# A graph kernel whose look-up results travel as extra columns of gathered rows

**Profiler page.** One profiled execution on the slowest core, in us unless ns is written; L12 is line 12 of the kernel. 1 busy time (PEld: TensorE's weight loads), 2 busy tenths in 40 slices (PEclk: granted clock), 3 DMA queues, 4 the chain that ended last, 5 costly groups with the idle time before them and its releaser, 6 DMA issues. The chain is left out here.

```text
span 4988.1 us, 78672 instructions
## 1 busy us (share of the span) xinstructions
PE 3773.1 (76%) x17758; PEld 2877.5 (58%) x17758; DVE 2430.8 (49%) x10556; ACT 1917.5 (38%) x5298; POOL 2961.6 (59%) x2962
## 2 busy tenths in 40 slices
PE   3746667724776775666337999888889889999998
PEld 2112256623665654555214777666667678888887
DVE  4957810002444444444435777766667633433433
ACT  0024434411332331222002777677667723333332
POOL 0777767776654556777303777655455456666665
PEclk9988989967998997777657999999999999999999
DMA  3018878824886884554323999899878733333332
GB/s 121 1 24 232 238 229 280 286 89 140 245 243 187 252 239 118 150 145 136 98 83 123 306 297 300 266 280 279 253 224 255 228 104 115 115 112 116 114 114 87
DMA packets 653341, 901.03 MB, mean 181 GB/s; under 512 B 136536, under 2 KB 527341, under 8 KB 653002
## 3 DMA queue, kind: packets, MB, share of 16 engines
q1 hardware_dynamic: 526762, 677.10, 42.7%
q0 software_dynamic: 126272, 220.52, 17.0%
HBM read 595.48 MB, written 348.67 MB: 189 GB/s over the span
## 5 line engine op out<-in xcount | busy, mean ns | idle before, releaser
L1753 PE MATMUL h_pz<-l1w,h_xT 128*128 128x256 f32 x3136 | 723.6, 384 | 1.5 <-issue 1.5
L1052 PE MATMUL a_ps<-a_xs,a_mw 128*128 128x257 f32 x1176 | 449.6, 469 | 314.5 <-DVE a_mw L920 192.7
L1753 PEld LDWEIGHTS h_pz<-l1w,h_xT 128*128 128x128 f32 x3136 | 580.9, 190 | 85.8 <-issue 1.9
L766 PEld LDWEIGHTS a_pg<-a_ty 128*128 128x128 f32 x2352 | 487.7, 210 | 98.9 <-ACT a_ty L894 4.4
L766 PE MATMUL a_pg<-a_ty 128*128 128x260 f32 (+1 forms) x2352 | 538.1, 356 | 3.2 <-ACT a_ty L894 3.2
L829 POOL DMA_INDIRECT a_xs<-l_rows,idx x392 | 396.7, 1012 | 212.1 <-PE a_ps L1052 95.9
L1616 POOL DMA_INDIRECT h_xs<-hop,idxh x392 | 396.1, 1010 | 213.0 <-PE h_ps L1772 134.3
L1052 PEld LDWEIGHTS a_ps<-a_xs,a_mw 128*128 128x128 f32 x1176 | 199.3, 213 | 405.7 <-DVE a_mw L920 266.9
L894 ACT ACTIVATE a_ty<-a_ty,dinv2rep 128x257 f32<-128x257 f32 x392 | 200.2, 511 | 595.8 <-DVE a_ty L931 351.2
L1329 PE MATMUL z_pz<-hmap,z_xT 128*128 128x256 f32 x1568 | 412.6, 386 | 0.0
L1543 PE MATMUL n_pz<-l1w,n_zT 128*128 128x256 f32 x1568 | 406.2, 382 | 0.0
(11 more groups left out here) (434 smaller groups left out, 8473.8 us busy)
## 6 DMA issues: line engine op xcount, KB each, us to landing
l_rows<-g_xm SPq DMA_DIRECT2D x98, 552.0 KB
l_rows<-a_ty SPq DMA_DIRECT2D x392, 138.0 KB
z_hin<-l_rows SPq DMA_DIRECT2D x98, 552.0 KB
a_xd<-l_rows SPq DMA_DIRECT2D x392, 128.5 KB
g_xin<-in_x SPq DMA_DIRECT2D x98, 512.0 KB
z_xin<-in_x SPq DMA_DIRECT2D x98, 512.0 KB
z_rows<-z_o SPq DMA_DIRECT2D x98, 512.0 KB
n_zin<-z_rows SPq DMA_DIRECT2D x392, 128.0 KB
```

Source lines behind the costliest of these rows:

```text
L766: last = pe.matmul(pg[k][:, P * k:XW], t[:, P * k:P * k + P], y[:, P * k:XW], start=False, stop=False)
L1052: pe.matmul(ps[u % RING][:, 0:W1], mw[:, u % RING, :], xs[:, r, 0:W1], start=True, stop=True).then_inc(ps_ready, 1)
L1753: last = pe.matmul(pz[u % 2][:], xT[:, r, c, :], kept_w[c // 2][:, c % 2, :], start=(c == 0), stop=(c == 7))
```

**Starting point.**

- time, median of 3: 4990.42 us (4984.73 to 4999.56)
- profiled execution: its own time, its span: 4989.94 us, 4988.1 us
- mean granted TensorE clock: 0.91
- busy: PE, DVE, ACT, POOL: 76%, 49%, 38%, 59%
- DMA: 901.03 MB, mean 181 GB/s

**Computes.**

```python
# first layer: three graph convolutions, each with a batch norm
src, dst, norm = gcn_norm(edge_index)      # self loops added; norm = deg^-1/2[src] * deg^-1/2[dst]
for W, b, g, be in ((W1, b1, g1, be1), (W2, b2, g2, be2), (W3, b3, g3, be3)):
    h = h @ W
    h = segment_sum(h[src] * norm[:, None], dst) + b
    h = (h - mean(h, 0)) * rsqrt(var(h, 0) + EPS) * g + be
x = layernorm(x + h)
# second layer: three sparse hops, then one combination
hops = [x]
for _ in range(3):
    hops.append(segment_sum(edge_val[:, None] * hops[-1][edge_col], edge_row))
x = layernorm(x + sum(hops[k] @ weight[:, :, k] for k in range(4)))
```

**Patch.**

- Node rows (`l_rows`) get two more columns, slot and degree factor (278 in all), written from the table that the gram stage loads. The rows of z get four more columns, which hold the slot after the sort. Both look-ups (196 indirect transfers each) and the second table's scatter and initialization are gone; the first aggregation pass and the first hop copy the values out of the rows that they gather. The first pass now gathers from the node rows, no longer from x.
- The slot after the sort is computed from the counts and bases of the ranking stage, whose keys are split in another way (row is bits 2 to 8 of the node, column is bits 9 and up with bits 0 and 1). Its one-hot operations read a 16-bit iota.
- Of the own-row tiles 70 stay in the ranking stage, written from its tile 130 on; 126 are in the gram stage, two per group. Of the record scatters 130 are in the gram stage and 66 in the second aggregation pass, one on every second tile.
- The gram stage loads whole rows from a copy of x that already has the constant columns, uses four buffers for them, and masks into a second tile for the left side of the product.

```diff
-XH = XW + 16
+SC = XW + 16
+DC = SC + 1
+XH = DC + 1
+ZW = F + 4
...
-OWN_FROM = 44
+OWN_FROM = 130
+OWN_RANK = 70
+REC_GRAM = 130
...
-        zrow = dram("z_rows", (NPAD, F))
+        zrow = dram("z_rows", (NPAD, ZW))
...
-        class LookUp:
-
-            def __init__(self, name, table_):
-                self.table = table_
-                self.looked = sem(f"{name}_looked")
-
-            def begin(self, pool):
-                self.top = pool.to_reg(NPAD - 1)
-
-            def pool(self, pool, u):
-                pool.indirect_dma_start(edge[:, u, :], None, self.table, bass.IndirectOffsetOnAxis(ap=other[:, u:u + 1], axis=0),
-                                        bounds_check=self.top, oob_is_err=False).then_inc(self.looked, 16)
-
-            def found(self, dve):
-                dve.wait_ge(self.looked, 16 * ET)
-
-        def run_beside(pool, guest):
+            def end(self, pool, n=ET):
+                pool.wait_ge(self.put, 16 * n)
+
+        def run_beside(pool, guest, a=0, b=ET):
...
-                            if own_rows and u > OWN_FROM:
-                                for x in range((u - 1 - OWN_FROM) * ET // (ET - 1 - OWN_FROM), (u - OWN_FROM) * ET // (ET - 1 - OWN_FROM)):
-                                    keep_own(x)
+                            if own_rows and u >= OWN_FROM and u - OWN_FROM < OWN_RANK:
+                                keep_own(u - OWN_FROM)
                             if u >= RING:
                                 sp.wait_ge(inrank, u - RING + 1)
                             sp.dma_start(rowb[:, u % RING, :], key_rows[u:u + 1, :].to_broadcast((P, P))).then_inc(row_in[u % RING], 16)
                         if own_rows:
+                            for u in range(ET - OWN_FROM, OWN_RANK):
+                                keep_own(u)
                             for r in range(R7):
-                                sp.wait_ge(own_put[r], 16 * (ET // R7))
+                                sp.wait_ge(own_put[r], 16 * (OWN_RANK // R7))
...
-                        link(v.tensor_scalar(ti[:], key[:], 127, None, ALU.bitwise_and))
-                        link(v.tensor_copy(hi[:], ti[:]))
-                        link(v.tensor_scalar(ti[:], key[:], 7, None, ALU.arith_shift_right))
+                        link(v.tensor_scalar(iotab[:], iota[:], -LO / 2.0, None, ALU.add))
+                        link(v.tensor_scalar(ti[:], key[:], 2, None, ALU.arith_shift_right))
+                        link(v.tensor_scalar(tk[:], ti[:], 127, None, ALU.bitwise_and))
+                        link(v.tensor_copy(hi[:], tk[:]))
+                        link(v.tensor_scalar(tk[:], key[:], 3, None, ALU.bitwise_and))
+                        link(v.tensor_copy(tf[:], tk[:]))
+                        link(v.tensor_scalar(ti[:], key[:], 9, None, ALU.arith_shift_right))
                         link(v.tensor_copy(lo[:], ti[:]))
+                        link(v.tensor_scalar(lo[:], lo[:], 4.0, -LO / 2.0, ALU.mult, ALU.add))
+                        link(v.tensor_tensor(lo[:], lo[:], tf[:], ALU.add))
                         dve.sem_inc(based, 1)
 
                         def hot(u, r, ready):
-                            v.tensor_scalar(ohl[:, r, :], iota[:], lo[:, bass.ds(u, 1)], None, ALU.is_equal).then_inc(ready, 1)
-                            v.tensor_scalar(ohh[:, r, :], iota[:, 0:P], hi[:, bass.ds(u, 1)], None, ALU.is_equal).then_inc(ready, 1)
+                            v.tensor_scalar(ohl[:, r, :], iotab[:], lo[:, bass.ds(u, 1)], None, ALU.is_equal).then_inc(ready, 1)
+                            v.tensor_scalar(ohh[:, r, :], iotab[:, LO // 2:LO // 2 + P], hi[:, bass.ds(u, 1)], None, ALU.is_equal).then_inc(ready, 1)
...
+                            for u in range(OWN_RANK):
...
-                xin = c2.enter_context(nc.sbuf_tensor("g_xin", [P, 2, 4, F], F32))
-                xm = c2.enter_context(nc.sbuf_tensor("g_xm", [P, 2, 4, XH], F32))
-                zero = c2.enter_context(nc.sbuf_tensor("g_zero", [P, XW], F32))
+                def tmp(x, shape, dt=F32):
+                    return c2.enter_context(nc.sbuf_tensor(f"g_{x}", shape, dt))
+                xr, xm = tmp("xr", [P, B, 4, XH]), tmp("xm", [P, 2, 4, F])
+                zero, tfull = tmp("zero", [P, XW]), tmp("tfull", [P, NT, 2])
+                xo = tmp("xo", [P, R7, F])
+                ti, t0, t1 = tmp("ti", [P, NT], I32), tmp("t0", [P, NT]), tmp("t1", [P, NT])
...
-                        def step(i, at):
-                            for b in range(2):
-                                g = 2 * i + b
-                                if at != 0:
-                                    sp.wait_ge(masked, 4 * (g - 1))
-                                sp.dma_start(xin[:, b].rearrange("p q f -> p (q f)"), xg[bass.ds(g, 1), :, :].rearrange("a p f -> (a p) f")).then_inc(x_in[b], 16)
-                                if not (at == 0 and b == 0):
-                                    store(g - 1, 1 - b)
-
-                        def store(g, b):
-                            sp.wait_ge(masked, 4 * (g + 1))
-                            sp.wait_ge(sided, g + 1)
-                            sp.wait_ge(ones_in, 32)
-                            sp.dma_start(hg[bass.ds(g, 1), :, :].rearrange("a p f -> (a p) f"), xm[:, b].rearrange("p q f -> p (q f)")).then_inc(stored[b], 16)
-                        loop(sp, step)
-                        store(GROUPS - 1, 1)
-                        for b in range(2):
-                            sp.wait_ge(stored[b], 16 * GI)
+                        def store(g):
+                            sp.wait_ge(cols_in, g + 1)
+                            sp.dma_start(hg[g], xr[:, g % B].rearrange(free)).then_inc(stored[g % B], 16)
+
+                        def keep_own(u):
+                            sp.wait_ge(own_got[u % R7], 16 * (u // R7) + 16)
+                            sp.dma_start(own[OWN_RANK + u], xo[:, u % R7, :]).then_inc(own_put[u % R7], 16)
+
+                        kept = 0
+                        for g in range(GROUPS):
+                            if g >= B:
+                                sp.wait_ge(used, g - B + 1)
+                                sp.wait_ge(stored[g % B], 16 * (g // B))
+                            sp.dma_start(xr[:, g % B].rearrange(free), xg[g]).then_inc(x_in[g % B], 16)
+                            if g >= 2:
+                                store(g - 2)
+                            while kept < ET - OWN_RANK and kept < 2 * g - 4:
+                                keep_own(kept)
+                                kept += 1
+                        store(GROUPS - 2)
+                        store(GROUPS - 1)
+                        for u in range(kept, ET - OWN_RANK):
+                            keep_own(u)
+                        for b in range(B):
+                            sp.wait_ge(stored[b], 16 * len(range(b, GROUPS, B)))
+                        for r in range(R7):
+                            sp.wait_ge(own_put[r], 16 * ((ET - OWN_RANK) // R7))
 
                     @block.gpsimd
                     def _(pool):
-                        run_beside(pool, guest)
-                        run_beside(pool, records)
-                        records.end(pool)
+                        node_top = pool.to_reg(NPAD - 1)
+                        for u in range(ET - OWN_RANK):
+                            if u >= R7:
+                                pool.wait_ge(own_put[u % R7], 16 * (u // R7))
+                            pool.indirect_dma_start(xo[:, u % R7, :], None, d["x"], bass.IndirectOffsetOnAxis(ap=dstJ[:, OWN_RANK + u:OWN_RANK + u + 1], axis=0),
+                                                    bounds_check=node_top, oob_is_err=False).then_inc(own_got[u % R7], 16)
+                        run_beside(pool, records, 0, REC_GRAM)
...
+                        for g in range(GROUPS):
+                            act.wait_ge(x_in[g % B], 16 * (g // B) + 16)
+                            if g >= 2:
+                                act.wait_ge(used, g - 1)
+                            for q in range(4):
+                                nc.scalar.activation(xm[:, g % 2, q, :], xr[:, g % B, q, 0:F], ACT.Copy, scale=nonU[:, 4 * g + q:4 * g + q + 1]).then_inc(masked, 1)
...
+                        for g in range(GROUPS):
+                            dve.wait_ge(x_in[g % B], 16 * (g // B) + 16)
+                            v.tensor_copy(xr[:, g % B, :, SC:XH], tfull[:, 4 * g:4 * g + 4, :]).then_inc(cols_in, 1)
...
+                        link(v.tensor_copy(ti[:], sbase[:]))
+                        link(v.tensor_scalar(ti[:], ti[:], 127, None, ALU.bitwise_and))
+                        link(v.tensor_copy(t0[:], ti[:]))
+                        link(v.tensor_tensor(t1[:], t0[:], sbase[:], ALU.subtract))
+                        link(v.scalar_tensor_tensor(t0[:], t0[:], float(NPAD + P * (ET - 1)), t1[:], ALU.add, ALU.add))
```

(161 more changed lines are left out.)

59 lines of the change are left out of this document (26 added, 33 removed).

**Outcome.** Faster: a run takes 2.3% less time than it did.

The changed kernel takes 4874.99 us (median of 4 runs, 4867.98 to 4880.16) against 4988.97 us before: ratio 0.9768, 95% interval 0.9747 to 0.9788, so 114 us less. The profiled execution has a span of 4878.4 us.

A forecast was written before the change was run, and what follows sets the result against it. It took VectorE to fill the count loop, GpSimd's 392 transfers to be the gram stage, and matmuls to bound the third hop. Terms -140 + 40 + 30 + 10 - 5 + 5 = -60 us gave 4930 us, range 4850 to 4995.

The forecast's parts named there:

- The ranking stage, forecast -140: Ranking stage: earlier copies remove a stall and the 16-bit iota shortens one-hot operations in both loops, -140 us.
- a stall of VectorE around 320 to 360 us: Ranking stage: the queue waits for own rows GpSimd has not begun to gather; starting at tile 130 removes 45 us.
- the iota in the second loop: Ranking stage, second loop: 16-bit iota shortens one-hot operations, perhaps 50 us, where TensorE and ScalarE keep 1.4 us per tile.
- the first term: Ranking stage, count loop, where VectorE is busy all 40 us: the 16-bit iota is worth 40 us.
- The gram stage, forecast +40: Gram stage: look-ups go, own tiles come; first 65 groups about 6.1 us each, stage near 560 us, +40 us.
- its way to slower: Gram stage about 610 us if own tiles and groups add; ranking gains little; total near 5050 us; slower 0.09.
- Pass 2, forecast +30: Second aggregation pass: a record on every second tile asks 1.94 us per tile over 131 tiles, +30 us.
- The dense stage, forecast -5: Dense stage: it loses its look-ups, but matmuls fill it, so only -5 us.
- The small terms: Pass 1: wider rows and weights that wait for the gather, +10 us; first hop: wider rows and slot copy, +5 us.

**Why the prediction was right in its direction and its range, and where its sum went wrong.**

The forecast was 4930 us (4850 to 4995) and faster; 4875 us was measured, 114 us less than before where 60 us less was forecast. The direction was right, and its main reason, the shorter ranking stage, held. That the time fell inside the range is in part luck, since two terms missed in opposite directions. The gram stage came out 121 us shorter than forecast; that alone would have put the sum at 4809 us, below the range. The dense stage, 43 us longer than forecast, and some 30 us of smaller terms brought it back. With the dense stage's one new wait taken out the kernel took 4824 us, outside the range.

**The main cause of the gain.** Two stages lost 214 us, and some 105 us came back elsewhere. The ranking stage went from 533 to 399 us and the gram stage from 528 to 447 us. The largest single part that a run takes apart is the place of the own rows (the 196 tiles of each edge slot's row of x, which GpSimd gathers and SyncE stores): with all of them back in the ranking stage and everything else as changed, the kernel took 4958 us, 83 us more than 4875 us. In that kernel the 126 tiles lengthened the ranking stage by 160 us, while in the gram stage they cost 76 us. The move pays because the gram stage had been made shorter: without own tiles it took 371 us against 528 us before, since 196 look-ups, 276 us of GpSimd's list with the gaps between them, and 66 of the 196 record scatters had left it. No run took the look-ups out alone, so how the rest divides among the parts of the change is not shown.

**The ranking stage, forecast -140, measured -133 us: the size was right, one attribution was not.** The forecast gave 40 us to the count loop (which counts the keys) through the 16-bit iota, 45 us to a stall of VectorE around 320 to 360 us, and perhaps 50 us to the iota in the second loop (which ranks the edges); these add up to 135. The count loop fell from 124.5 to 86.0 us, and with a 32-bit iota it took 124.5 us again, so the first term stands. The second loop fell from 383.5 to 288.2 us, but a 32-bit iota brought back only 12 us of that. The other 84 us are waits of VectorE for its row of keys: 86.6 us in 46 waits before (54.2 us in the stall, the rest in 45 short ones), 0.2 us after. That the sum came out near is luck: the iota gave 38 us less than forecast there, and the waits for keys about as much more. In that loop TensorE waits for ScalarE and ScalarE for TensorE at nearly every tile (193 and 194 waits for 196 tiles), and a tile takes 1.45 us with VectorE busy for 35 of 40 us, so a shorter VectorE operation is worth little. SyncE issues key rows and own-row stores from one ordered list; while it stood before an own row not yet gathered, the next key row was not even requested. With all 196 own tiles in the stage, but their stores begun at tile 130, the loop took 289.6 us, so it is the start of the stores that counts.

**The gram stage, forecast +40, measured -81 us: the step that failed.** The forecast saw that 392 transfers of GpSimd at 1.3 us were the whole stage, and that these would go. Then it priced the incoming own tiles by DMA share: 1.1 us each, because 31 of them had filled 40 us at a share of 0.86, and 3.5 us for a group, because a group took 4.0 us at 0.85 (by its matmuls it was 3.8 us); together, so it said, 6.1 us per group. A group and two own tiles at these prices are 5.7 us, so 24 us of its 395 us for the first 65 groups are a slip in the sum; its way to slower has 595 us of gram stage by its own paces where it says 610. The rest is the price. Measured: 4.05 us. The share is the time that packets took, and it is not the used part of a capacity. The stage moved 280 GB/s at 0.85 before and 409 GB/s at 1.04 after. By bytes at 400 GB/s, a rate known only from the changed kernel, the sum comes out: a group's load and store are 2 x 0.569 MB, 2.85 us, two own tiles are 4 x 0.131 MB, 1.3 us, together 4.2 us. For the first 65 groups that is 263 to 270 us instead of the forecast's 395, and that accounts for the 121 us between the forecast's stage and the measured one within a few us.

**What made that rate possible.** The rate depended on how many groups could be under way. With three row buffers in place of four the gram stage took 616 us instead of 447, the kernel 5044 us in one execution, more than before the change, and a group took 6.1 us with own tiles and 6.2 us without: there each new load waits for a store issued one group earlier, and SyncE stood before such stores for 106 of 200 us and 84.5 of 100 us. With six buffers a group with own tiles stayed at 4.2 us and 398 GB/s, so more row buffers than four do not raise the rate of 400 GB/s; whether the transfers or the seven buffers of the own tiles hold it there was not tried. A group without own tiles fell from 3.7 to 2.9 us at 384 GB/s, so there four are too few. The forecast mentioned the buffers in no term. The Trainium skill's page "DMA: Bandwidth & Descriptors", section "Where 436 GB/s comes from", sets 435 GB/s for the SBUF side and about 358 GB/s for what HBM gives each of two cores, and says of transfers between HBM and SBUF that the second binds. This trace's 402 GB/s over 220 us, with one core running, lies above the second and below the first, so for one core alone the measurement decides; no run here had the other core at work.

**What ends the gram stage.** It is still GpSimd's list: own gathers until 789 us, then 130 records in 169 us, 1.3 us each. With all 196 records there the stage grew by 90 us to 536 us, while six row buffers, which made the late groups 0.8 us shorter, left it at 445 us. The forecast had this right. (It put the stage's 392 transfers before the change at 518 us; at its 1.3 us each they are 510 us.)

**Pass 2, forecast +30, measured +34 us.** A record on every second tile makes GpSimd the limit, 31 transfers in 40 us and 2.0 us per tile (1.94 forecast). Without those records the pass took 364.5 us against 396.6, and 362.2 before the change.

**The dense stage, forecast -5, measured +38 us: the second step that failed.** The forecast looked at what left the stage, GpSimd's transfers, which were not its limit, and not at what came in. VectorE's small copy of the slot column stood behind a wait for the store of two groups earlier, ahead of the last step of the statistics, for which ScalarE waits. With the same copy made in the next group's last quarter the stage took 528.7 us, 50 us less, and the kernel 4824 us. So the wait cost 50 us, and without it the stage is 12 us shorter than before the change. That these 12 us come from the transfers that left is likely but was not tried by itself, nor what the wider rows cost beside them.

**The small terms.** Pass 1 grew by 2 us (10 forecast) and the first hop by 14 us (5 forecast). In the first hop GpSimd's waits moved from TensorE's matmuls (160 us) to VectorE's slot copy (140 us), and the granted clock stayed at 0.96 or more in all full stretches. Whether that order or the 1040-byte rows cost the 14 us was not tried; nor were the 7 us more ahead of the ranking stage, which lay between 3 and 7 us in the traces of the changed kernel and its variants.

**What to carry to other kernels.**

Price added DMA traffic by bytes against the best rate that the mix reaches, and ask what depth of buffers the stage has; a DMA share of 0.85 at 280 GB/s left room for 120 GB/s more, but only once the ring was deep enough to use it. When an operation is added to an engine's ordered list, read the wait in front of it before its duration: a 0.17 us copy behind a store's landing cost 50 us in 98 groups, and the same copy made in the next group gave them back. Shortening an operation pays only in a loop whose full engine is its own: the same 16-bit iota gave 39 us in one loop and 12 us in the next.

**What the runs showed of the hardware.**

- The DMA share reached 1.04 at 409 GB/s and 0.97 at 317 GB/s, so it passes 1 and is no measure of the rate that is left.
- The depth of the ring sets the rate until something else does: a group without own tiles takes 6.2, 3.7 and 2.9 us with three, four and six buffers (196, 317 and 384 GB/s), the last with TensorE busy for 38.5 of 40 us. With own tiles it takes 4.05 us at 409 GB/s with four and 4.2 us at 398 GB/s with six.
- The 392-column comparison on VectorE fell from a median of 421 to 319 ns with a 16-bit iota, the 128-column one from 274 to 243 ns. The Trainium skill's page "VectorE: DVE Perf Modes", section "The perf-mode tier table (the rule you actually need)", gives `tensor_scalar` four times the base rate for 16-bit operands in SBUF and twice for 32-bit ones, a factor of two between them on long rows. The table is for 2048 elements. Here, with a 32-bit key for each partition as scalar operand, the factor was 1.3 at 392 columns and 1.1 at 128. From 128 to 392 columns the operation grows by 147 ns in 32 bits and by 76 ns in 16 bits, 0.56 and 0.29 ns per column, a factor of 1.9, and on this growth the trace agrees. What is left at no columns, an estimate from the same four medians, is some 205 ns in either type, and that keeps the gain on short rows small.
